# One signal per edge and weights operation in a four-layer graph network

## The diff under test

Each `edges` and each `weights` operation raises its semaphore by itself. VectorE waits before each weights operation for the one edge operation that it reads. In `attend` TensorE waits head by head, in `attend3` matmul by matmul. In the first layer the operations of a pair are taken head by head, the two key blocks of a head behind each other; in the last layer the order stays key block by key block (`DIRECT` is empty). The steps of each engine keep their order.

```diff
--- before.py
+++ after.py
@@ -31,6 +31,7 @@
 FLOOR = 2.0 ** -80
 GV = P + 1
 NBLOCKS = 2
+DIRECT = ()
 GROUPS = ((0, 3), (3, 6), (6, 8))
 UNITS = [(g, nb) for g in range(3) for nb in range(NBLOCKS)]
 PAIR = 2
@@ -208,7 +209,7 @@
             return [(self.head_added, heads_added(g, UNITS[args[0]][0]))]
         if name in ("spread0", "spread3"):
             s = int(name[-1])
-            return [(self.edge_done[s], count("scalar", f"edges{s}", g, *args))]
+            return [(self.edge_done[s], NBLOCKS * PAIR * count("scalar", f"edges{s}", g, *args))]
         if name == "hidden2":
             return [(self.gate_done[args[0]], g + 1)]
         if name == "turn_silu":
@@ -236,6 +237,22 @@
             done += NBLOCKS * (GROUPS[args[0]][1] - GROUPS[args[0]][0])
             if (graph, args) == (g, (group,)):
                 return done
+
+
+def parts(g, s, c):
+
+    heads = range(PAIR * c, PAIR * (c + 1))
+    if s == 0 or g in DIRECT:
+        return [(h, m) for h in heads for m in range(NBLOCKS)]
+    return [(h, m) for m in range(NBLOCKS) for h in heads]
+
+
+def part_count(engine, name, s, g, h, m=None):
+
+    c = h // PAIR
+    order = parts(g, s, c)
+    last = max(order.index((h, k)) for k in range(NBLOCKS) if m in (None, k))
+    return len(order) * (count(engine, f"{name}{s}", g, c) - 1) + last + 1
 
 
 def plan_banks():
@@ -497,11 +514,10 @@
                     (group, n), p = UNITS[u], g % 2
                     out_bank = claim(g, "attend", u)
                     lo, hi = GROUPS[group]
-                    pe.wait_ge(sig.weight_ready[0], max(count("vector", "weights0", g, c)
-                                                        for c in range(lo // PAIR, (hi - 1) // PAIR + 1)))
-                    pe.wait_ge(sig.val_ready, max(count("scalar", "values", g, 2 * half + m)
-                                                  for half in range(lo // 4, (hi - 1) // 4 + 1) for m in range(NB)))
                     for h in range(*GROUPS[group]):
+                        pe.wait_ge(sig.weight_ready[0], max(part_count("vector", "weights", 0, g, k) for k in range(lo, h + 1)))
+                        pe.wait_ge(sig.val_ready, max(count("scalar", "values", g, 2 * half + m)
+                                                      for half in range(lo // 4, h // 4 + 1) for m in range(NB)))
                         k = (h - GROUPS[group][0]) * GV
                         for m in range(NB):
                             mm = pe.matmul(out_bank[:, k:k + GV], Wt[p][:, m, h, n * P:(n + 1) * P], G[p][:, m, h, :],
@@ -584,11 +600,12 @@
                     out_bank = claim(g, "attend3")
                     pe.wait_ge(sig.V3_ready, g + 1)
                     for c in range(H3 // PAIR):
-                        pe.wait_ge(sig.weight_ready[3], count("vector", "weights3", g, c))
                         for m in range(NB):
                             for k in range(PAIR):
+                                h = PAIR * c + k
+                                pe.wait_ge(sig.weight_ready[3], part_count("vector", "weights", 3, g, h, m))
                                 mm = pe.matmul(out_bank[k * HALF:(k + 1) * HALF, c * N:(c + 1) * N],
-                                               V3[g % 2][:, m, PAIR * c + k, :], Wt3[g % 2][:, m, PAIR * c + k, :],
+                                               V3[g % 2][:, m, h, :], Wt3[g % 2][:, m, h, :],
                                                start=m == 0, stop=m == NB - 1)
                     mm.then_inc(sig.out3T_done, 1)
 
@@ -686,8 +703,8 @@
                     p = g % 2
                     act.wait_ge(sig.keys_turned[s], g + 1)
                     if g >= 2:
-                        act.wait_ge(sig.weight_ready[s], max(count("vector", f"weights{s}", g - 2, c)
-                                                             for c in range(heads[s] // PAIR)))
+                        act.wait_ge(sig.weight_ready[s], max(part_count("vector", "weights", s, g - 2, h)
+                                                             for h in range(heads[s])))
                     turned = bank(g, f"turn_K{s}")[:, 0:NB * heads[s]].rearrange("p (b h) -> p b h", b=NB)
                     nc.scalar.activation(E2[s][p][:, :, :], turned, ACT.Exp, scale=slope[s]).then_inc(sig.E2_done[s], 1)
                     nc.scalar.activation(E[s][p][:, :, :], turned, ACT.Exp)
@@ -704,13 +721,12 @@
                             act.wait_ge(sig.attn_done, last_attend(g - 2))
                         else:
                             act.wait_ge(sig.out3T_done, g - 1)
-                    for m in range(NB):
-                        for h in range(PAIR * c, PAIR * (c + 1)):
-                            k = h - PAIR * c
-                            last = nc.scalar.activation(weight_buffer[s][p][:, m, h, :],
-                                                        bank(g, f"spread{s}", c)[:, k * N:(k + 1) * N], ACT.Relu,
-                                                        scale=E[s][p][:, m, h:h + 1], bias=minus_E2[s][p][:, m, h:h + 1])
-                    last.then_inc(sig.edge_done[s], 1)
+                    for h, m in parts(g, s, c):
+                        k = h - PAIR * c
+                        nc.scalar.activation(weight_buffer[s][p][:, m, h, :],
+                                             bank(g, f"spread{s}", c)[:, k * N:(k + 1) * N], ACT.Relu,
+                                             scale=E[s][p][:, m, h:h + 1],
+                                             bias=minus_E2[s][p][:, m, h:h + 1]).then_inc(sig.edge_done[s], 1)
 
                 def norm(g, s):
                     p, dst = g % 2, normed[s][g % 2]
@@ -952,13 +968,12 @@
                 def weights(g, s, c):
                     p = g % 2
                     dve.wait_ge(sig.limit_ready, g + 1)
-                    dve.wait_ge(sig.edge_done[s], count("scalar", f"edges{s}", g, c))
-                    for m in range(NB):
-                        for h in range(PAIR * c, PAIR * (c + 1)):
-                            w = weight_buffer[s][p][:, m, h, :]
-                            last = nc.vector.scalar_tensor_tensor(out=w, in0=w, scalar=E2[s][p][:, m, h:h + 1],
-                                                                  in1=limit[g][:, m, :], op0=ALU.add, op1=ALU.min)
-                    last.then_inc(sig.weight_ready[s], 1)
+                    for h, m in parts(g, s, c):
+                        w = weight_buffer[s][p][:, m, h, :]
+                        dve.wait_ge(sig.edge_done[s], part_count("scalar", "edges", s, g, h, m))
+                        nc.vector.scalar_tensor_tensor(out=w, in0=w, scalar=E2[s][p][:, m, h:h + 1],
+                                                       in1=limit[g][:, m, :], op0=ALU.add,
+                                                       op1=ALU.min).then_inc(sig.weight_ready[s], 1)
 
                 def head_sum(g, group):
```

## The program it belongs to

```python
x = _layernorm(x + _L0_gnn_ref(x, adj, ...))   # 8-head attention, sigmoid
x = _layernorm(x + _L1_gnn_ref(x, adj, ...))   # adj @ x, two dense layers, relu
x = _layernorm(x + _L2_gnn_ref(x, adj, ...))   # adj @ x, two dense layers, RMS norm, silu
x = _layernorm(x + _L3_gnn_ref(x, adj, ...))   # 4-head attention
# _L0_gnn_ref
feat_proj = (feats @ fc_w + fc_b).reshape(bs, n, HEADS, dim).transpose(0, 2, 1, 3)
logits = q + jnp.swapaxes(k, -1, -2)
masked = logits + (1.0 - adj_mat[:, None]) * NEG
masked = jax.nn.leaky_relu(masked, negative_slope=0.01)
attn = jax.nn.softmax(masked, axis=-1)
out = attn @ feat_proj
# _L3_gnn_ref
e = jnp.where(e > 0, e, LRELU_SLOPE * e)
e = jnp.where(adj[:, None, :, :] > 0, e, NEG_INF)
attn = jax.nn.softmax(e, axis=-1)
out = jnp.einsum('bhnm,bhmd->bhnd', attn, h)
```

## Where the time went without the edit

| | |
|---|---|
| median of 3 runs | 142.6 us (142.47 to 142.89) |
| the profiled execution | 141.97 us |
| span of its slowest core (core 5) | 140.2 us (all cores: 137.3 to 140.2) |
| TensorE matmul busy | 121.8 us (87%) |
| VectorE busy | 119.0 us (85%) |
| ScalarE busy | 93.2 us (66%) |
| `edges` operations, ScalarE, x96 | 46.2 us, 590 ns each |
| `weights` operations, VectorE, x96 | 43.3 us, 515 ns each |
| `attend` matmuls, x256 | 32.6 us |
| `attend3` matmuls, x64 | 9.5 us |
| mean granted clock of the cores | 0.938 to 0.950 |

### Its profile

How to read it: one execution, slowest core, us unless ns; L and a number is a source line. 1 busy time by engine, 2 the same in 40 slices (tenths; PEclk the granted TensorE clock), 3 DMA queues, 4 the chain that set the end, 5 groups by cost and what they waited for, 6 DMA issues and landing times.

```text
span 140.2 us, 2640 instructions; the slowest of 8 cores (137.3 to 140.2 us)
## 1 busy us (share of the span) xinstructions
PE 121.8 (87%) x766; PEld 92.1 (66%) x766; DVE 119.0 (85%) x411; ACT 93.2 (66%) x227; POOL 53.2 (38%) x94
## 2 busy tenths in 40 slices
PE   6999999499999999999999999999976896696710
PEld 2378463499588867998789789687765653463410
DVE  5428969988999989999999968898999999957991
ACT  4006699977978999797361676666997698639200
POOL 1002066333006840690667457445506334500231
PEclk9995999869999999999999999999999999559995
DMA  4799870000000000000000000000000000010012
GB/s 111 207 270 250 268 261 8 0 0 2 0 0 5 0 2 0 0 7 0 0 0 5 0 0 5 0 5 0 0 0 0 0 5 0 2 37 0 0 37 75
DMA packets 4573, 5.47 MB, mean 39 GB/s; under 512 B 336, under 2 KB 3920, under 8 KB 4560
## 3 DMA queue, kind: packets, MB, share of 16 engines
q1 hardware_dynamic: 4560, 5.32, 13.6%
HBM read 4.79 MB, written 0.52 MB: 38 GB/s over the span
## 4 chain that ended last, share of the span: by engine, by line
PE 53%; DVE 25%; ACT 8%; issue 7%; POOL 3%; POOLq 1%; DVEq 0%; ACTq 0%
PE bank L507 18%; PE bank L493 8%; DVE Wt L959 7%; ACT Wt L710 5%; PE bank L590 4%; DVE zsum L981 3%; PE bank L617 3%; PE bank L519 3%; DVE x L1011 3%; PE bank L437 2%; PE bank L476 2%; PE bank L546 2%; DVE gate L1028 2%; DVE tanh L1035 2%; PE bank L537 1%
## 5 line engine op out<-in xcount | busy, mean ns | idle before, releaser
L710 ACT ACTIVATE Wt<-bank,minus_E,E 128x256 f32<-128x256 f32 x96 | 46.2, 590 | 3.0 <-PE bank L476 2.9
L959 DVE SCALAR_TENSOR_TENSOR Wt<-Wt,E,limit 128x256 f32<-128x256 f32 x96 | 43.3, 515 | 1.3 <-ACT Wt L710 1.0
L507 PE MATMUL bank<-G,Wt 128*128 128x129 f32 x256 | 32.6, 285 | 2.3 <-ACT Wt L710 2.1
L507 PEld LDWEIGHTS bank<-G,Wt 128*128 128x128 f32 x256 | 31.4, 200 | 3.7 <-ACT Wt L710 3.2
L981 DVE SCALAR_TENSOR_TENSOR zsum<-bank,rden,zsum 128x128 f32<-128x128 f32 x56 | 15.6, 343 | 0.3
L493 PE MATMUL bank<-Wp,xT 128*128 128x512 f32 x32 | 15.4, 598 | 0.2 <-ACT Wp L626 0.2
L590 PE MATMUL bank<-Wt,V 128*64 128x256 f32 x64 | 9.5, 448 | 2.7 <-DVE Wt L959 2.7
L647 ACT COPY G<-bank 128x512 f32<-128x512 f32 x16 | 9.5, 632 | 1.3 <-PE bank L493 1.1
L590 PEld LDWEIGHTS bank<-Wt,V 128*64 128x64 f32 x64 | 5.3, 158 | 5.5 <-issue 4.4
L476 PE MATMUL bank<-row_R,select 72*128 72x256 bf16 x48 | 8.9, 288 | 0.0
L563 PEld LDWEIGHTS bank<-late_sb,silT 128*128 128x128 f32 x64 | 7.6, 191 | 1.8 <-ACT silT L647 1.0
(11 more groups left out here) (139 smaller groups left out, 238.9 us busy)
## 6 DMA issues: line engine op xcount, KB each, us to landing
adjT<-adjT SPq DMA_DIRECT2D x4, 256.0 KB, 10.1
late_sb<-late SPq DMA_DIRECT2D x1, 833.0 KB, 11.7
rows_sb<-row_pack SPq DMA_DIRECT2D x1, 704.0 KB, 11.2
xT<-xT SPq DMA_DIRECT2D x4, 128.0 KB, 7.4
fpw_sb<-fpw SPq DMA_DIRECT2D x1, 512.0 KB, 6.7
x_in<-x SPq DMA_DIRECT2D x4, 128.0 KB, 10.9
out<-x SPq DMA_DIRECT2D x4, 128.0 KB, 1.8
fold_sb<-fold SPq DMA_DIRECT2D x1, 320.0 KB, 4.3
```

What stands on the lines that cost most here:

```text
L507: mm = pe.matmul(out_bank[:, k:k + GV], Wt[p][:, m, h, n * P:(n + 1) * P], G[p][:, m, h, :], start=m == 0, stop=m == NB - 1)
L710: last = nc.scalar.activation(weight_buffer[s][p][:, m, h, :], bank(g, f"spread{s}", c)[:, k * N:(k + 1) * N], ACT.Relu, scale=E[s][p][:, ...
L959: last = nc.vector.scalar_tensor_tensor(out=w, in0=w, scalar=E2[s][p][:, m, h:h + 1], in1=limit[g][:, m, :], op0=ALU.add, op1=ALU.min)
```

## A guess before measuring

TensorE and VectorE were taken as near full from 35 to 50 us, with gain only where TensorE idles for batches of four weights operations: 0.6 us first layer + 2.1 us last = 2.7 us, so 139.9 us, range 138.2 to 141.8.

## Timing with the edit

Change in run time: -2.5%.

The changed kernel takes 138.73 us (median of 6 runs, 137.64 to 139.26) against 142.63 us before. The ratio is 0.9745, 95% interval 0.9692 to 0.9797: 2.5% faster, 3.9 us between the medians. (A program on all eight cores is at times slower on the cores of one die, at a lower clock; the ratio leaves such runs out, the medians do not.) The forecast was 139.9 us.

A forecast was written before the change was run, and what follows sets the result against it.

The forecast's parts named there:

- the two places where the gain was looked for: TensorE's idle times of 2.13 us at graph 0's first attention unit and 2.52 us in the last layer, awaiting four weights operations.
- The sum: Gain from TensorE starting sooner in the first and last layers: 0.6 + 2.1 = 2.7 us, so 139.9 us.
- 0.6 us in the first layer: Graph 0's first attention unit: head 2 goes some 0.8 us earlier, of which about 0.6 us is carried through the full stretch.
- 2.6 or 1.5 us in the last: Last layer's sixteen matmuls: end near 121.4 at full clock or 122.5 at the low one, against 124.0.
- the 2.1 us of the sum: Last layer: mean of the full-clock gain of 2.6 us and the low-clock gain of 1.5 us.
- Whether the shorter gaps keep the clock up: Last layer, granted clock 0.69 over 120 to 130 us: left open, so the 2.6 and 1.5 us were averaged.
- The first unit's heads 0 and 1: Graph 0's first attention unit: their weights, written before 24.59, let them go at once; TensorE had idled 2.13 us until 26.36.
- VectorE's side: VectorE's own work is not shortened, so only about 0.6 us of the first unit's gain is carried through the full stretch.
- the full stretch: 35 to 50 us: TensorE and VectorE 14.82 and 14.86 us busy of 15; splitting a signal buys nothing by itself.
- The extra waits: Added semaphore waits: mostly find their semaphores raised already, so charged nothing.
- The forecast for the slower side, 144.2 us: Some 80 more waits ahead of matmuls at 20 ns cost 1.6 us, tail gain swallowed by VectorE's queue; chance of slower 0.04.

## Review

### Why the prediction was right in time and wrong in cause

139.9 us were predicted and 138.73 measured (142.63 before), inside the range of 138.2 to 141.8. The direction and most of the size held, and so did the two places where the gain was looked for; the cause that the sum was mainly built on did not.

- **The main cause.** TensorE's idle time ahead of the first attention unit went from 2.1 to 1.25 us and that ahead of the second `attend3` from 2.5 us to nothing, and its granted clock no longer falls from 2.4 to 1.2 GHz behind them. Shown by leaving the kernel as it was and letting TensorE multiply zeros in those two places: 139.34 us, ratio 0.9774 (0.974 to 0.9808), so 3.3 of the 3.9 us, with no real product released earlier. On the median core the zeros bring 2.3 of the 4.3 us that it gains from its first edges operation to its end, VectorE's single waits on top of them 1.2 us, and TensorE's earlier start at most the last 0.8 us. It is the last layer that counts for the slowest core: with the first layer put back as it was the kernel took 139.02 us, with the last layer put back 141.55 us. The Trainium skill, "TensorE: Matmul & The Clock Gate", section "What's actually happening", says that the clock is gated to half or full by how busy the engine has been; the traces agree, with only 1.0 and 0.5 granted.
- **The sum took the earlier start of the first products for the gain: 0.6 us in the first layer, 2.6 or 1.5 us in the last.** This step failed as a cause. The start itself is worth about 0.4 us in each layer: with TensorE waiting for whole pairs, VectorE's single waits and the zeros the kernel took 138.94 us, the change 138.73 us, and the two parts of a core's span differ by 0.4 us each. Of the 2.6 us, 1.7 us were the slow clock's from the first, as they were read from a core where the sixteen matmuls took 3.68 us in place of 1.95. On the six cores whose clock was full there, the second `attend3` ended 4.9 us behind the start of VectorE's weights before and 4.4 us with the change: 0.5 us. That the 2.1 us of the sum lie near the 2.0 us that the median core gained in the last part of its span (22.0 to 20.0 us) is luck, as it got the rest elsewhere: its last `attend3`, 8 us later, had taken some 3.4 us at the low clock, and VectorE had waited 1.4 us behind the slowed TensorE.
- **Whether the shorter gaps keep the clock up was left open.** They do in most places: in the last part of the span all eight cores had a low stretch before, and one of eight with the change (core 3, which takes 21.4 us there in place of 20.0). I averaged the two outcomes, 2.6 and 1.5 us, where the full clock came true on the slowest core: it took 22.8 us for this part before and 20.0 us with the change.
- **The first unit's heads 0 and 1 were to go at once, with no idle time of 2.1 us ahead of them.** TensorE still idled 1.25 us, and the unit began 0.9 us sooner. The PSUM bank (TensorE's output memory) that this unit writes to is freed by a batch of edges on ScalarE, and that comes after the weights of heads 0 and 1 are there. The products of zeros, which read no weights, could not start sooner either: they waited 1.26 us for the same bank. I read the wait of TensorE as one for weights and did not look at the bank. The first layer's 0.6 us was mis-sized too: it is 1.6 us on the median core (85.9 to 84.3).
- **VectorE's side was to bring nothing, as nobody waits for weights in the full stretch.** VectorE waited for edges instead, 0.72 us once in the middle, and it lost 0.7 us in one batch to GpSimd. With VectorE back to waiting for whole batches and all else of the change in place, the kernel took 140.29 us, ratio 0.983, 1.6 us above the change. The 0.7 us came by luck: the single wait shifted VectorE by 0.17 us against GpSimd, and the delay went over to GpSimd. Without TensorE's single waits VectorE's are worth only 1.0 us on the slowest core (141.44 us, against 142.44 of the kernel before beside it), for there the low clock rules.
- **The extra waits were charged with nothing.** This held. Twelve `attend` matmuls take 1.50 us in a timeline row before and after, and four weights operations 1.67 us with one signal or with four. The Trainium skill, "VectorE: DVE Perf Modes", section "The DRAIN you can't avoid", gives the same time for eight copies with a signal after each as with one at the end; the traces agree. The forecast for the slower side, 144.2 us, took 20 ns on each of some 80 more waits for a cost on top; the code adds 104 of them ahead of matmuls, and no run shows such a cost.
- **The slowest core.** The time is that of the slowest of eight cores, and low stretches fall on them unevenly. VectorE's single waits alone brought six of eight cores to 134.9 to 136.4 us and left two at 139.7 and 139.8 us, so the kernel took 141.44 us; the zeros took it to 138.94 us. The prediction was worked out on one core, the slowest, and took its low clock for that of all. With the change, the slowest core's low stretch comes behind another idle time, of 2.91 us near 30 us.

### What to carry to other kernels

Where TensorE idles a micro-second or two at a hand-over and the granted clock falls behind it, price the slower matmuls that follow, up to some 8 us later and on the slowest core, before you price the idle time itself. Put a few products of zeros into the idle time of the old kernel as a test: it separates what an earlier start gives from what the clock gives, in one short edit. Look at all cores, for the one whose trace you read may not be typical. For a wait, look for everything that has to be raised, the output bank too; and split the signal on both sides of the middle engine, since VectorE's wait on ScalarE was worth at least as much here as TensorE's earlier start.

### What the runs showed of the hardware

- TensorE's clock fell behind idle times of 1.8 to 2.5 us, not in all cases. In the kernel before, TensorE idled 2.5 us ahead of the second `attend3` on each core and 1.8 us shortly before the last one; two cores were at 1.2 GHz from 119.5 us on for 6.8 us, six for 3.4 us or more from 127 to 129 us. With the 2.5 us filled, the same 1.8 us of idle time had no low stretch behind it until the last `attend3` was done, on any of eight cores. Over the profiled executions, the cores with a low stretch between the start of the second `attend3` and the end of the last one are eight of eight in the kernel before, with 2.5 us of idle time ahead of the second; both of the two with 2.5 us and one of the six with 1.8 us where only the first layer was changed; three of eight where VectorE's single waits alone had cut it to 1.8 us; and none, none, one, one and two of eight in the five kernels that had filled it or let TensorE start with the first weights. Behind the 2.0 to 2.1 us ahead of the first attention unit the clock fell on seven of the eight cores of the kernel before.
- A core that begins sooner need not end sooner. In the changed kernel core 2 reached its first edges at 16.3 us, the others at 18.0 to 18.9; it then idled 2.91 us at 29 to 32 us, waiting for logits of a later graph, ran 6.8 us at the low clock and took 88.9 us for the first part, where the others took 84.3. It is no rule: with VectorE's single waits and the zeros, the two cores that began at 17.0 us were the fastest (133.9 and 134.0 us).

```profile
32.25 1.03 PE L493 MATMUL bank<-row_R,select 72*128 72x256 bf16 x4 [2.91 <-DVE logs L920]
```

- Between VectorE and GpSimd 0.15 us decide who loses. In the batch of weights of graph 1 that comes first in the last layer, GpSimd's subtraction (36x256) came 0.26 to 0.27 us behind the start of VectorE's first operation in four of the eight kernels measured here and on all their cores, the kernel before among them, and VectorE took 2.38 or 2.39 us; it came 0.42 to 0.44 us behind in the four others, and VectorE took 1.66 or 1.67 us and GpSimd about 1.7. The Trainium skill, "SBUF — State Buffer", section "SBUF: two separate sides", describes a port pair that a VectorE operation with two SBUF inputs and a GpSimd operation hold for a whole instruction, the first one there blocking the other. The traces agree in that one of the two is delayed, by 0.7 or 1.0 us, and the other hardly or not at all. They go further in one point, and there the traces decide: where GpSimd came 0.42 to 0.44 us behind, it was held until VectorE's whole batch of four was through, not for one instruction.
